# Products of gathered rows with their weights, in four operations a group instead of one or two

## The edit

In the spline passes each of the two products is split into halves of the group's tiles, so that four operations of 512 elements stand for two of 1024. In the nine-kernel pass the one product of 2304 elements becomes four of 576, of two tiles each. The semaphore is still raised by the last of them only.

```diff
@@ spline_conv, message
                 v.wait_ge(s[f"rows{x}"], 16 * G * i + 16 * G)
                 for d1 in range(2):
-                    o = v.tensor_tensor(prod[:, :, 4 * d1:4 * d1 + 4], rows[:, x, :, line * d1:line * d1 + 4 * F].rearrange(
-                        "p g (k f) -> p g k f", k=4), bc(weights[:, :, 4 * d1:4 * d1 + 4, None], [EP, G, 4, F]), ALU.mult)
+                    for few in (slice(0, G // 2), slice(G // 2, G)):
+                        o = v.tensor_tensor(prod[:, few, 4 * d1:4 * d1 + 4], rows[:, x, few, line * d1:line * d1 + 4 * F].rearrange(
+                            "p g (k f) -> p g k f", k=4), bc(weights[:, few, 4 * d1:4 * d1 + 4, None], [EP, G // 2, 4, F]), ALU.mult)
                 o.then_inc(s["products"], 1)
@@ nine_kernels, message
                 v.wait_ge(s[f"z{x}"], 16 * G * i + 16 * G)
-                v.tensor_tensor(prod, rows[:, x].rearrange("p g (k f) -> p (g k) f", k=9), bc(weights[:, :, None], [EP, G * 9, C]),
-                                ALU.mult).then_inc(s["products"], 1)
+                for few in range(4):
+                    here = slice(few * G * 9 // 4, (few + 1) * G * 9 // 4)
+                    o = v.tensor_tensor(prod[:, here], rows[:, x, few * G // 4:(few + 1) * G // 4].rearrange("p g (k f) -> p (g k) f", k=9),
+                                        bc(weights[:, here, None], [EP, G * 9 // 4, C]), ALU.mult)
+                o.then_inc(s["products"], 1)
```

## The program it belongs to

```python
def spline_conv(x, row, col, basis, idx, W, b):       # 64 features, then 32
    z = jnp.einsum('ni,kio->nko', x, W).reshape(N * K, Fout)
    gathered = z[col[:, None] * K + idx]              # [E, 8, Fout]
    msg = jnp.einsum('es,eso->eo', basis, gathered)
    out = jax.ops.segment_sum(msg, row, num_segments=N)
...
def _L2_gnn_ref(x, pseudo, weight, root_w, root_b, edge_index):
    basis = _basis(pseudo)                            # [E, 9]
    messages = jnp.einsum('ek,ei,kio->eo', basis, x[row], weight)
    out = jnp.zeros(...).at[col].add(messages)
```

## Where the time went without the edit

| | before |
|---|---|
| median of 3 runs | 10,321.6 us (10,298.51 to 10,336.25) |
| the profiled execution, its own time | 10,330.69 us |
| its span | 10,328.9 us |
| GpSimd busy | 6,144.2 us (59%) |
| VectorE busy | 6,135.8 us (59%) |
| TensorE matmul busy | 5,240.0 us (51%) |
| ScalarE busy | 2,800.0 us (27%) |
| products of the spline passes, 612 operations | 724.2 us of VectorE |
| products of the nine-kernel pass, 102 operations | 261.0 us of VectorE |

### Its profile

How to read it: one execution, slowest core, us unless ns; L and a number is a source line. 1 busy time by engine, 2 the same in 40 slices (tenths; PEclk the granted TensorE clock), 3 DMA queues, 4 the chain that set the end, 5 groups by cost and what they waited for, 6 DMA issues and landing times. The chain is left out here.

```text
span 10328.9 us, 87823 instructions
## 1 busy us (share of the span) xinstructions
PE 5240.0 (51%) x22876; PEld 3227.1 (31%) x22877; DVE 6135.8 (59%) x9015; ACT 2800.0 (27%) x6810; POOL 6144.2 (59%) x5710
## 2 busy tenths in 40 slices
PE   6000026465333327888888885733333777753333
PEld 3000025354222224444444442222222333332222
DVE  5000068333889878888888885455556999951111
ACT  0000000432000005666666664200001666630000
POOL 3777710000777746666666660177774777757775
PEclk9999999677555557787778776555556999976555
DMA  1000000688777751111111112755553333320001
GB/s 31 4 4 4 4 17 4 201 295 273 221 220 223 222 131 21 19 18 18 18 19 18 18 17 86 266 162 161 160 160 89 99 99 99 99 44 13 13 14 12
DMA packets 341278, 928.68 MB, mean 90 GB/s; under 512 B 156159, under 2 KB 191917, under 8 KB 328450
## 3 DMA queue, kind: packets, MB, share of 16 engines
q0 software_dynamic: 260608, 609.81, 23.8%
q1 hardware_dynamic: 80598, 318.17, 9.8%
HBM read 641.94 MB, written 284.76 MB: 90 GB/s over the span
## 5 line engine op out<-in xcount | busy, mean ns | idle before, releaser
L689 POOL DMA_INDIRECT work<-z_tab,idxz x1632 | 1869.1, 1145 | 2031.2 <-ACTq L680 1534.6
L642 PE MATMUL ps<-work 128*128 128x391 bf16 x11424 | 2161.7, 352 | 389.4 <-DVE work L561 222.0
L715 PE MATMUL ps<-work 128*64 128x125 f32 (+2 forms) x4896 | 1105.4, 415 | 2363.8 <-DVE work L954 1645.8
L715 PEld LDWEIGHTS ps<-work 128*64 128x64 f32 (+2 forms) x4896 | 860.6, 190 | 2609.6 <-issue 2525.5
L642 PEld LDWEIGHTS ps<-work 128*128 128x128 bf16 x11424 | 1170.0, 104 | 1435.7 <-issue 445.9
L603 ACT ACTIVATE work<-work 128x96 bf16<-128x96 bf16 x4488 | 1211.7, 360 | 118.1 <-DVE work L568 114.8
L538 POOL DMA_INDIRECT work<-zl_tab,idx x816 | 950.9, 1165 | 372.1 <-issue 263.1
L255 POOL DMA_INDIRECT rec_tab<-basis,idx x800 | 949.2, 1187 | 361.1 <-issue 243.5
L538 POOL DMA_INDIRECT work<-h_tab,idx x816 | 782.9, 959 | 636.9 <-DVE work L1337 294.2
L947 DVE TENSOR_TENSOR work<-work,basis 128x1024 f32<-128x1024 f32 x612 | 724.2, 1225 | 664.5 <-DMA work<-z_tab,idxz 664.2
L689 POOL DMA_INDIRECT work<-y_tab,idx x816 | 817.3, 1002 | 318.1 <-issue 248.4
(11 more groups left out here) (288 smaller groups left out, 6742.1 us busy)
## 6 DMA issues: line engine op xcount, KB each, us to landing
z_tab<-work SPq DMA_DIRECT2D x100, 1680.0 KB
z_tab<-work SPq DMA_DIRECT2D x100, 700.0 KB
work<-z_tab,idxz POOLq DMA_INDIRECT x1632, 4.0
work<-ew_tab SPq DMA_DIRECT2D x102, 256.0 KB
z_tab<-work SPq DMA_DIRECT2D x100, 195.0 KB
work<-h_tab,idx POOLq DMA_INDIRECT x816, 2.4
work<-t_tab,idx POOLq DMA_INDIRECT x816
work<-zl_tab,idx POOLq DMA_INDIRECT x816, 2.8
```

Source lines behind the costliest of these rows:

```text
L642: mm = pe.matmul(ps[:, 2 * u + h, 0:HW], w, ohr[:, x, k, h * HW:(h + 1) * HW], start=False, stop=False, skip_group_check=True)
L689: gp.indirect_dma_start(rows[:, x, k, :], None, table, bass.IndirectOffsetOnAxis(ap=idx[:, g * G + k:g * G + k + 1], axis=0)).then_inc(s[f ...
L715: mm = pe.matmul(flat[0:F, bass.ds(to[k], P)], out_of(x, k), local[:, x, k, :], start=False, stop=False, skip_group_check=True)
```

## Timing with the edit

Change in run time: -1.4%.

The kernel with the change takes 10,171.51 us (median of 4 runs, 10,167.72 to 10,175.79) against 10,321.6 before: a ratio of 0.9857, with a 95% interval of 0.9838 to 0.9875, or 150 us less. The profiled execution has a span of 10,174.1 us, 154.8 us under that of before.

What follows compares the result with a forecast made beforehand. The prediction took GpSimd's gathers to set the pace in all three passes; gains of 65 us (nine-kernel, capped by VectorE), 40 and 15 us (spline) sum to about 120 us, giving 10,200 us, range 10,120 to 10,290.

Steps and rivals of the forecast that it cites:

- the gathers set the pace in all three passes: All three passes: GpSimd's busy time plus 0.30 us of issue per gather fills nearly the whole, such as 897.5 + 229 of 1130 us.
- a gather under a product ends 0.82 us after it: Nine-kernel pass: a gather starting during the 2304-element product lasts 2.61 us; one under the reduction takes 0.95.
- the splits add 0.15, 0.15 and 0.23 us of VectorE a group: Products of the three passes: two, two and three added operations; a split adds 159 ns, of which 83 overlap between successive products.
- The spline passes were forecast at 40 and 15 us: Spline passes: gains of 0.2 us x 204 = 40 us and 0.15 us x 102 = 15 us.
- freed gathers meet later products and adds: Spline passes: gathers let go early are held again by later products and adds, leaving gains of 40 and 15 us.
- the case in which the forecast would have had the kernel slower: Shifted gathers each caught again by the 1024-element add: 0.4 us more in 306 groups, less 65, 10,380 us; slower 0.07.
- The nine-kernel pass was forecast at 65 us: Nine-kernel pass: VectorE caps the gain at roughly 0.65 us x 102 = 65 us.
- Its hold was to fall to about 0.7 us a group: Nine-kernel pass: the holding of gathers by VectorE, about 1.7 us a group, falls to about 0.7 us.

## Review

### Why the prediction held, and where its terms were off

The gain of 150 us comes from GpSimd. Its gathers (one indirect DMA for each tile of 128 edges) set the pace of the three changed passes, and VectorE's products had held single gathers in them. With shorter products the hold, the sum over all gathers of what they take above a free gather's 0.946 us, fell from 504 to 349 us in those passes, and their lengths fell by 146 us together. That the products do this through their second operand in SBUF is shown by a run in which they were left as long as before and read their weights from PSUM (a constant in place of the weights): none of 708 gathers that started well inside a product was held, while all 297 that started well inside the halving add behind the spline products, as long as one of these but with both operands in SBUF, were; the kernel took 10,072.4 us against 10,329.8. That a gather goes free at the end of the operation that runs when it asks is shown by cutting the nine-kernel product in two: with 1728 elements ahead of 576 the products held 86.2 us, with 576 ahead of 1728, 147.9. How much time a cut then gives is less sure: before that run, the order with less hold was expected to shorten its pass to 1140 to 1175 us and took 1199.8, as freed gathers were held by other operations.

- That the gathers set the pace in all three passes was right for the spline passes. Where the hold fell, the length fell by the same number: 57.8 us of length and 57.7 of hold in the first, 44.9 and 44.9 in the second. In the nine-kernel pass it was right only in the main: 52.5 us of hold gave 43.3 of length, as GpSimd now also waits for VectorE's reduction there (14.7 us).
- That a gather under a product ends 0.82 us after it, and one under the reduction does not wait, was right, with the exception of gathers that wait through several operations (below). Of the gathers more than 0.15 us late, nine in ten of every pass end 0.81 to 0.83 us after a VectorE operation's end. The Trainium skill, SBUF — State Buffer, section "Who interferes with whom", says that a VectorE instruction with two SBUF inputs contends with a GpSimd instruction that reads SBUF, and that a reduction never does; the traces agree (2.61 us under the product, 0.95 under the reduction, 0.95 under the product with PSUM weights; the gathers here read their row numbers from SBUF). The same section tells of a probe in which a tensor-tensor operation did not stall a DMA. For the gathers here it does, and the measurement decides.
- That the splits add 0.15, 0.15 and 0.23 us of VectorE a group, 69 us in all: 79 measured (782.5 - 724.2 and 281.4 - 261.0). In the spline passes none of it shows in the length, which fell by as much as the hold.
- The terms were mis-sized, in opposite directions. The spline passes were forecast at 40 and 15 us, and gave 57.8 and 44.9. The forecast let freed gathers meet later products and adds, and they did: in the first spline pass the first halving add, which had held none, now holds 120.3 us. That is the case in which the forecast would have had the kernel slower, each freed gather caught once more by the 1024-element add: it came about in 199 of 204 groups, at 0.60 us each, and in 94 of 102 of the second pass. But these holds came in the place of the products' (151.0 and 80.4 us before, 1.1 and 30.5 after), not on top of them. The forecast also left out that the shift takes the gathers out of the way of the one-hot operation (it makes the matrices for the scatter), whose holds fell from 31.6 to 1.0 us and from 61.1 to 5.0.
- The nine-kernel pass was forecast at 65 us, with VectorE as the cap, and gave 43.3. Its hold was to fall to about 0.7 us a group and fell to 1.24. The products still hold 93.0 us; some 64 of these are 22 gathers that wait through all four parts, about 2.9 us each, where the forecast let every gather go at the next end. So VectorE, at 98%, is not quite the cap. It is with the weights in PSUM, at 99%, where the pass takes 1130.3 us and GpSimd waits 88.3 us for the reduction.
- Another 16.9 us come from the last pass, which the change does not touch and the forecast did not have. There the one-hot operations hold gathers, and how many differs from profile to profile: over the six of this study, with the same code in this pass, it took 1048.8 to 1070.3 us, in step with its hold of 28.5 to 50.1. What sets the number is not shown, so this part cannot be credited to the change.

So the errors of the terms partly balanced, and that the time came within 30 us of the forecast is in part luck: 55 us forecast and 103 measured in the spline passes, 65 and 43 in the nine-kernel pass, none and 17 in the last, and 8 lost elsewhere. The range, 32 to 202 us of gain, was wide enough to take any one of these errors alone.

The timeline of one of the 22 long holds, in the kernel after:

```profile
8107.18 0.61 DVE L561 TENSOR_TENSOR work<-work 128x384 bf16<-128x384 bf16 x2
...
8107.44 3.84 POOL L538 DMA_INDIRECT work<-zl_tab,idx  x1 [0.30 <-issue]
8107.71 2.75 DVE L1479 TENSOR_TENSOR work<-work,basis 128x576 f32<-128x576 f32 x4
...
8110.50 4.13 DVE L1483 TENSOR_REDUCE work<-work 128x256 f32<-128x2304 f32 x1
```

and one of the usual kind, 300 us later:

```profile
8408.90 2.75 DVE L1479 TENSOR_TENSOR work<-work,basis 128x576 f32<-128x576 f32 x4
...
8409.23 1.24 POOL L538 DMA_INDIRECT work<-zl_tab,idx  x1 [0.30 <-issue]
8410.77 1.04 POOL L538 DMA_INDIRECT work<-zl_tab,idx  x1 [0.30 <-issue]
8411.68 4.10 DVE L1483 TENSOR_REDUCE work<-work 128x256 f32<-128x2304 f32 x1
```

The first gather starts 0.27 us before the products, at the start of the last bf16 operation (one of those that prepare the scatter), and ends 0.82 us after the last of the four parts (8110.46). The second starts 0.33 us into them and is let go at the end of the first part, 0.75 us in.

### What to carry to other kernels

Where indirect DMAs set the pace, read their mean duration against that of a free one, and look what VectorE runs under the long ones: a tensor-tensor operation with both operands in SBUF costs the gather the rest of its own length, in the nine-kernel pass 1.6 us (2.61 against 0.95). Cutting that operation pays as long as the gathers, not VectorE, are the limit: the cuts added 79 us of VectorE here. With one operand in PSUM the products held no gather, and needed no cuts; what it costs to bring real weights into PSUM was not measured, as the run had a constant there. A cut moves the gathers in time, so ask which two-operand operation they meet next, and expect passes that were not touched to differ as well: the last pass, unchanged, took between 1048.8 and 1070.3 us.

### What the runs showed of the hardware that was not expected

- A held gather is not always let go between two VectorE operations that follow each other without a gap: 22 gathers waited through four products, 2.9 us each. All of them start together with the last bf16 operation, 0.27 to 0.28 us ahead of the products, which follow it without a gap; the three that start 0.22 to 0.31 us ahead and pass in 0.94 to 0.95 found VectorE idle, as that operation had ended 0.47 to 1.43 us ahead of the products. Why these 22 are not let go at the end of a part, as 77 others that started inside the first, second or third part were, is open; no run tried it. With 1728 elements ahead of 576, 8 gathers show the like: each began under one short operation with two operands in SBUF and waited 2.4 us, to the end of a chain of operations behind it.
- VectorE operations and gathers lock into step. In the first spline pass a free gather and its issue take 1.25 us, two products of the change 1.2 (a product starts every 0.60 us); that a gather which meets the seam between two products tends to meet the next but one is a likely reason, which no run tests. Its products held 168 gathers before and 3 after, while the 1024-element add behind them went from none to 199.
- A gather that gets in first delays VectorE a little in its turn: where one starts 0.01 to 0.03 us into the 500-element one-hot operation, it passes and the operation takes 0.72 to 0.74 us instead of 0.67 to 0.68. That was so in 58 of 204 before and 132 after, and the mean rose from 691 to 712 ns.
